# A metaformer layer on one core: the first layer norm by way of centred TensorE products, and a tail of eight groups

## The chip, the cores and the metric

The kernel runs on one core of a Trainium2 chip. The metric is the device time of one execution in microseconds (us); lower is better. The core has five engines that run their own instruction streams and meet at semaphores: TensorE (PE; PEld is its weight load), VectorE (DVE), ScalarE (ACT), GpSimd (POOL) and SyncE (SP), which here only issues transfers.

## The reference

The input x has the shape (2, 64, 64, 64), that is 8192 tokens of 64 channels. What is computed, shortened:

```python
def _ln_c(v, eps=1e-06):                     # over the channels
    m = jnp.mean(v, axis=1, keepdims=True); s = jnp.var(v, axis=1, keepdims=True)
    return (v - m) / jnp.sqrt(s + eps)

n = _ln_c(x)
a, b, g = n @ Wa + ba, n @ Wb + bb, sigmoid(n @ Wg + bg)
x = x + (g * einsum('bijk,bikl->bijl', a, b)) @ Wo + bo
t = tokens(x)                                # (8192, 64)
n = _ln_t(t)                                 # layer norm, eps 1e-5
p, idx = top_k(softmax(n @ router_w.T), 2)   # 8 experts, hidden width 682
gates = p / (sum(p) + 1e-9)
t = t + sum over the 2 picks of gate * (silu(n @ w1[e].T) * (n @ w3[e].T)) @ w2[e].T
```

All of it is in float32.

## The kernel before

**Start.** SP loads x in two halves of rows into `x_in` (in the buffer `arena`). DVE (L637) and ACT (L479) each copy one batch of a half into `x_pairs`, which pairs the two batches along the free dimension. TensorE transposes them (L927) so that partitions hold (batch, column) and the free dimension holds (row, channel). The rows are taken in four groups of 16 (1024 elements per partition), one group in two PSUM banks, `bank2(g)`.

**First layer norm.** ACT copies a transposed group from PSUM to `xt` (L482), which is also the residual of later. DVE sums it over the channels (L609) and makes the negated mean (L610). GpSimd adds it into `ln1` (L418, `centre`). ACT squares into the one buffer `squared` (L493, waits until DVE has read the group before), DVE sums the squares (L614). After the fourth group, one square root on ACT (L510) and one reciprocal on DVE (L652) serve all rows, and DVE scales the four groups (L654). Between its squares ACT copies the first four experts' transposed w1 and w3 from PSUM (L487), which TensorE transposes behind x (L945, L948). ACT loads the table of Sigmoid with a dummy activation (L511).

**Convolution.** TensorE then waits for the small weights, for `wa_p` (DVE, L648), for the four copied experts and for ACT; it centres the router weights (L975), and runs the products for a (L987) and the gate (L995) in four groups and for b (L1008). DVE and ACT empty PSUM (L516, L520, L661). Then come the other four experts' transposes, the a-b products (L1035), gating, the output product (L1046) and x1 = x + result (L676).

**Routing.** The second layer norm runs the same functions on x1, with GpSimd centring into `ln2`. Then come the logits, the two picks per token, and a sort of the picks by expert into 71 tiles of 256 rows. DVE writes `gather_idx` (L808) at its end.

**Loop.** GpSimd gathers each tile's rows (L436) and scatters each tile's results to `y_dram` (L442), two indirect transfers of each kind per tile. TensorE, ACT and DVE compute the tile's experts in between (L1100 to L1134).

**Tail.** When all is scattered, SP loads the two picks of every token back in four groups (L378, 512 KB each, pick 0 into `xt`, pick 1 into `g_mat`). `x1_back` was loaded earlier (L370). For each group DVE adds the picks (L905) and then the residual (L906). TensorE transposes back to channels (L1184), ACT and DVE each copy half (L588, L913), and SP stores two transfers per group (L384).

Order within an engine is the order in which the code is written, and each wait holds up what is behind it on that engine.

Of the kernel before, what the change touches and what calls it, by code (L numbers as in the profile page):

```python
# [61 lines left out]
def metaformer_kernel(nc, x, Wa, ba, Wb, bb, Wg, bg, Wo, bo, router_w, w1, w2, w3, out):  # L62
    with ExitStack() as ctx:
# [67 lines left out]
        squared = y_both  # L131
        ln2_t = [loop_mem[:, i * BANK:(i + 1) * BANK] for i in range(2)]
# [76 lines left out]
        s_wa = sem("a_weights_ordered")  # L209
        s_xt = sem("x_transposed")  # L210
        s_xc = sem("xt_copied")
# [55 lines left out]
        s_yin = [sem(f"picks_loaded{q}") for q in range(4)]  # L267
        s_sum = sem("picks_summed")
        s_ot = sem("out_transposed")
        s_oc_a = sem("out_copied_by_act")  # L270
        s_oc_v = sem("out_copied_by_dve")
# [20 lines left out]
        def span(buf, g):  # L292
            return buf[:, 8 * g:8 * g + 8, :].rearrange("p h c -> p (h c)")

# [7 lines left out]
        def _(sp):  # L302
# [70 lines left out]
            for j in range(UNROLL):  # L373
                sp.wait_ge(m_sc[j], (ROUNDS if j < LAST else ROUNDS - 1) * NQ * 16)
            for q in range(4):
                for k in range(K):
                    y_v = y_dram[k * N:(k + 1) * N, :].rearrange("(p h) c -> p h c", p=P)
                    sp.dma_start(group(y_in[k], q), group(y_v, q)).then_inc(s_yin[q], 16)  # L378
            for q in range(4):
                sp.wait_ge(s_oc_a, q + 1)  # L380
                sp.wait_ge(s_oc_v, q + 1)
                for half in range(2):
                    r0 = half * HH + q * 8
                    sp.dma_start(out[:, :, r0:r0 + 8, :].rearrange("b c h w -> c b (h w)"),  # L384
                                 y_out[half * C:(half + 1) * C, :, q * 8:q * 8 + 8, :].rearrange("c b h w -> c b (h w)")).then_inc(s_out, 16)
            sp.wait_ge(s_out, 4 * 2 * 16)

        @block.gpsimd
        def _(pool):
# [25 lines left out]

            def centre(src, dst, gr, base):
                pool.wait_ge(s_mean, base + gr + 1)
                g.tensor_tensor(group(dst, gr), group(src, gr), per_row_group(1, gr).unsqueeze(2).to_broadcast([P, GH, C]),  # L418
                                ALU.add).then_inc(s_cen, 1)
# [41 lines left out]
        def _(act):  # L461
# [27 lines left out]
            def squares(g, base):  # L489
                act.wait_ge(s_cen, base + g + 1)  # L490
                if base + g >= 1:
                    act.wait_ge(s_var, base + g)
# [714 lines left out]
```

## Time and profile before

| | before |
|---|---|
| median of three runs | 542.48 us (541.88 to 543.57) |
| the profiled execution | 541.26 us |
| its span, first to last instruction | 539.5 us |
| busy: PE, DVE, ACT, POOL | 425.8, 342.0, 225.6, 306.8 us |
| mean granted clock of TensorE | 0.902 |
| first a product (L987) | at 35.30 us |
| first gather (L436) | at 147.99 us |
| last scatter (L442) ends | at 514.5 us |

The span is the time between the first and the last instruction in the trace, and the execution's own time has 1.76 us around it. Busy times are sums over the span and say nothing of where an engine was waited for. The granted clock is a share of 2.4 GHz; its two levels are 0.5 (1.2 GHz) and 1.

### The profile page before, as it was taken

What the parts mean: (1) busy time and instruction counts of PE and PEld (TensorE: products, weight loads), DVE (VectorE), ACT (ScalarE), POOL (GpSimd) and SP (SyncE); (2) the same over time, 40 slices, a digit from 0 to 9 for tenths busy, and PEclk for the clock granted to TensorE, in tenths of its full rate; (3) what the DMA queues carried; (4) which work ended last, traced back from release to release, by engine and by line L of the source; (5) the groups of instructions that cost most, each with busy time, mean ns of one, the idle gap of its engine ahead of it and who ended that gap; (6) DMA issues with size and microseconds to landing.
All of it is one profiled execution on the core that took longest, in us unless ns stands there. A gap on an engine that the chain in (4) does not pass through costs nothing.

```text
span 539.5 us, 11462 instructions
## 1 busy us (share of the span) xinstructions
PE 425.8 (79%) x3804; PEld 316.5 (59%) x3804; DVE 342.0 (63%) x806; ACT 225.6 (42%) x489; POOL 306.8 (57%) x319
## 2 busy tenths in 40 slices
PE   0649979405559999999999999898989899889414
PEld 0515858304447777777777776666666676666213
DVE  1561278889937767666667676666666666656335
ACT  1655305693014444444444444434344343444101
POOL 5330004100077777777777777777777777777710
PEclk9959989555859999999999999999999999999855
DMA  8900001307065555444444554444344443557167
GB/s 176 221 16 2 29 28 60 123 0 330 16 212 144 172 173 174 168 166 165 167 164 151 172 171 169 149 151 169 126 172 145 156 165 129 173 128 261 43 253 221
DMA packets 47371, 78.37 MB, mean 145 GB/s; under 512 B 21040, under 2 KB 30256, under 8 KB 46960
## 3 DMA queue, kind: packets, MB, share of 16 engines
q1 hardware_dynamic: 36288, 63.29, 33.3%
q0 software_dynamic: 9344, 14.69, 11.3%
q10 hardware_dynamic: 1712, 0.04, 0.3%
q8 instruction: 15, 0.25, 0.2%
q14 instruction: 12, 0.10, 0.1%
HBM read 22.81 MB, written 13.30 MB: 67 GB/s over the span
## 4 chain that ended last, share of the span: by engine, by line
PE 42%; POOL 25%; DVE 10%; issue 10%; ACT 6%; DMA 4%; ACTq 1%; POOLq 0%; SPq 0%; DVEq 0%
PE ps L1121 17%; POOL y_rows_of_picks L442 12%; POOL loop_mem L436 11%; PE ps L1134 10%; ACT arena L543 3%; PE ps L1100 3%; DMA loop_mem<-token_rows,gather_idx 3%; PE ps L1106 2%; PE ps L1008 2%; PE ps L1124 2%; DVE g_mat L769 2%; PE ps L1046 2%; PE ps L995 2%; DVE arena L669 1%; DMA g_mat<-y_rows_of_picks 1%
## 5 line engine op out<-in xcount | busy, mean ns | idle before, releaser
L436 POOL DMA_INDIRECT loop_mem<-token_rows,gather_idx x142 | 140.1, 987 | 91.8 <-DVE gather_idx L808 48.8
L1121 PE MATMUL ps<-x_tile,w_ring 64*128 64x256 f32 x1420 | 174.7, 390 | 0.0
L442 POOL DMA_INDIRECT y_rows_of_picks<-loop_mem,scatter_idx x142 | 140.2, 987 | 43.3 <-issue 39.6
L840 DVE TENSOR_TENSOR a_mat<-loop_mem,ps 128x512 f32<-128x512 f32 x142 | 97.7, 688 | 97.6 <-ACT loop_mem L558 93.9
L1121 PEld LDWEIGHTS ps<-x_tile,w_ring 64*128 64x128 f32 x1420 | 132.7, 188 | 40.3 <-issue 27.2
L558 ACT ACTIVATE loop_mem<-ps 128x512 f32<-128x512 f32 x142 | 84.8, 597 | 98.3 <-PE ps L1121 98.3
L1134 PE MATMUL ps<-a_mat,w_ring 128*64 128x256 f32 x852 | 107.6, 388 | 0.0
L568 ACT COPY y_both<-ps 128x256 f32<-128x256 f32 x71 | 26.4, 372 | 119.3 <-PE ps L1134 119.3
L1134 PEld LDWEIGHTS ps<-a_mat,w_ring 128*64 128x64 f32 x852 | 54.8, 136 | 32.4 <-issue 10.7
L1100 PE MATMUL ps<-ident,loop_mem 128*128 128x128 f32 x142 | 31.1, 301 | 27.1 <-DMA loop_mem<-token_rows,gather_idx 27.1
L823 DVE COPY x_tile<-ps 128x256 f32<-128x256 f32 x71 | 30.1, 424 | 24.6 <-PE ps L1106 19.5
L418 POOL TENSOR_TENSOR g_mat<-a_mat,stat 128x1024 f32<-128x1024 f32 x4 | 7.6, 1901 | 55.4 <-DVE stat L610 55.4
L1100 PEld LDWEIGHTS ps<-ident,loop_mem 128*128 128x128 f32 x142 | 14.6, 143 | 37.5 <-issue 27.7
L1084 PE MATMUL ps<-g_mat,a_mat 128*128 128x142 bf16 x128 | 14.1, 284 | 22.1 <-DVE g_mat L769 22.1
L851 DVE TENSOR_REDUCE loop_mem<-ps 128x128 f32<-128x256 f32 x71 | 29.5, 415 | 2.5 <-PE ps L1106 2.5
L843 DVE TENSOR_TENSOR a_mat<-loop_mem,ps 64x256 f32<-64x256 f32 x71 | 30.0, 423 | 1.0
L1124 PEld LDWEIGHTS ps<-x_tile,w_ring 64*128 64x128 f32 x284 | 27.8, 189 | 3.3
L560 ACT ACTIVATE loop_mem<-ps 128x256 f32<-128x256 f32 x71 | 27.3, 384 | 4.6 <-PE ps L1124 0.7
L842 DVE TENSOR_TENSOR a_mat<-loop_mem,ps 128x256 f32<-128x256 f32 x71 | 29.2, 411 | 0.0
L1106 PE MATMUL ps<-ident,y_both 128*128 128x128 f32 x142 | 27.3, 274 | 1.1 <-ACT y_both L568 1.1
L1124 PE MATMUL ps<-x_tile,w_ring 64*128 64x128 f32 x284 | 27.8, 273 | 0.0
L1084 PEld LDWEIGHTS ps<-g_mat,a_mat 128*128 128x128 bf16 x128 | 12.6, 156 | 23.6 <-DVE g_mat L769 23.6
(167 smaller groups left out, 440.8 us busy)
## 6 DMA issues: line engine op xcount, KB each, us to landing
w_ring<-w_all SPq DMA_DIRECT2D x71, 384.0 KB
w_ring<-w_all SPq DMA_DIRECT2D x71, 192.0 KB
token_rows<-arena SPq DMA_DIRECT2D x1, 4352.0 KB, 12.4
loop_mem<-L_ffn_w_dram SPq DMA_DIRECT2D x16, 160.0 KB
loop_mem<-token_rows,gather_idx POOLq DMA_INDIRECT x142
y_rows_of_picks<-loop_mem,scatter_idx POOLq DMA_INDIRECT x142
arena<-x_dram SPq DMA_DIRECT2D x4, 512.0 KB, 8.2
x_rows<-a_mat SPq DMA_DIRECT2D x1, 2048.0 KB, 6.3
```

What stands on the lines that cost most here:

```text
L436: g.indirect_dma_start(x_rows[j][:, q, :], None, rows_dram, bass.IndirectOffsetOnAxis(ap=gather_idx[:, t, q:q + 1], axis=0)).then_inc(m_x[ ...
L442: g.indirect_dma_start(y_dram, bass.IndirectOffsetOnAxis(ap=scatter_idx[:, t, q:q + 1], axis=0), y_rows[j][:, q * C:(q + 1) * C], None).th ...
L558: a.activation(silu_buf[p], ps[:, 2 * p, :], ACT.Silu).then_inc(m_s, 1)
L823: v.tensor_copy(x_tile[j % RING][:, :], ps[:, 7, 0:TILE]).then_inc(m_xc, 1)
L840: v.tensor_tensor(h, silu_buf[p], ps[:, 2 * p + 1, :], ALU.mult).then_inc(m_hd, 1)
L843: v.tensor_tensor(h[0:TP, TILE:2 * TILE].rearrange("p (i n) -> p i n", i=2), silu_buf[p][0:TP, TILE:2 * TILE].rearrange("p (i n) -> p i n" ...
L851: v.reduce_sum(y_added[j % 2].rearrange("p (q c) -> p q c", q=NQ), ps[:, 7, TILE:2 * TILE].rearrange("p (q i c) -> p q c i", q=NQ, i=2), a ...
L1100: ins = t_.transpose(ps[:, 7, q * P:(q + 1) * P], x_rows[j][:, q, 0:2 * C], ident[:, :])
L1106: ins = t_.transpose(ps[:, 7, TILE + q * P:TILE + (q + 1) * P], y_halves[j % 2][:, q * P:(q + 1) * P], ident[:, :])
L1121: ins = t_.matmul(ps[:, bank, c % 2 * TILE:(c % 2 + 1) * TILE], w13_ring[j % RING][k, c * P:(c + 1) * P], x_tile[j % RING][k, :], start=Tr ...
L1124: ins = t_.matmul(ps[:, bank, TILE:TILE + HALF], w13_ring[j % RING][k, TAIL_AT:W13], x_tile[j % RING][k, half * HALF:(half + 1) * HALF], s ...
L1134: ins = t_.matmul(ps[half, 6, 0:TILE], w2_ring[jb % RING][:, c, :], h_buf[jb % 2][c // 2][:, c % 2 * TILE:(c % 2 + 1) * TILE], start=c < 2 ...
```

## The change

**First layer norm.** DVE alone copies both batches of the first half of x, and batch 0 of the second; ACT keeps batch 1 of the second. TensorE multiplies a group by the centring matrix `centre_c` (identity minus 1/64 within each batch's channels, which was there for the router weights), so that the centred values stand in PSUM (`x_centred`). ACT squares them from there into one of four buffers (`squares_of`), DVE sums, ACT takes the square root of that group alone, and DVE takes the reciprocal and scales from PSUM into `ln1`. The plain transposes that the residual needs (`x_transposed`) follow in the same banks when they come free; three of them wait for scaled groups. GpSimd's centring and DVE's sums of the first layer norm are gone. The second layer norm keeps its order, with the four buffers. ACT loads the Sqrt table at the start and again ahead of the second four experts' copies. DVE's copy of `wa_p`, with its wait for all conv matrices, moves ahead of the first variance. The four experts' copies come behind the layer norm on ACT. GpSimd's zeroing of `w2_all` moves ahead of the second layer norm.

**Tail.** The picks are loaded in eight groups, pick 0 by SP and pick 1 by ACT (256 KB each). TensorE multiplies `x1_back` by the identity into all eight PSUM banks as soon as they are free, and adds the summed picks on top. DVE makes one add per group, ACT all copies; the last two stores are half as large.

The diff, without declarations and most of what is removed:

```diff
+        squares_of = [arena[:, i * GH * C:(i + 1) * GH * C] for i in (0, 2, 1, 3)]
...
+        def load_picks(eng, k, n):
+            y_v = y_dram[k * N:(k + 1) * N, :].rearrange("(p h) c -> p h c", p=P)
+            eng.dma_start(span(y_in[k], n), y_v[:, 8 * n:8 * n + 8, :].rearrange("p h c -> p (h c)")).then_inc(s_yin[n], 16)
+        CENTRED_AT, PLAIN_AT = (0, 1, 3, 2), (2, 0, 1, 3)
...
+            all_scattered(sp)
+            for n in range(8):
+                load_picks(sp, 0, n)
+            def store_rows(n0, n1):
+                sp.wait_ge(s_oc, n1)
                 for half in range(2):
-                    r0 = half * HH + q * 8
-                    sp.dma_start(out[:, :, r0:r0 + 8, :].rearrange("b c h w -> c b (h w)"),
-                                 y_out[half * C:(half + 1) * C, :, q * 8:q * 8 + 8, :].rearrange("c b h w -> c b (h w)")).then_inc(s_out, 16)
-            sp.wait_ge(s_out, 4 * 2 * 16)
+                    r0, r1 = half * HH + 4 * n0, half * HH + 4 * n1
+                    sp.dma_start(out[:, :, r0:r1, :].rearrange("b c h w -> c b (h w)"),
+                                 y_out[half * C:(half + 1) * C, :, 4 * n0:4 * n1, :].rearrange("c b h w -> c b (h w)")).then_inc(s_out, 16)
+            for q in range(3):
+                store_rows(2 * q, 2 * q + 2)
+            store_rows(6, 7)
+            store_rows(7, 8)
+            sp.wait_ge(s_out, 5 * 2 * 16)
...
+            pool.wait_ge(s_xp, 3)
+            g.memset(w2_all[:, :, :, :], 0.0).then_inc(s_const, 1)
+            for gr in range(LN_GROUPS):
+                pool.wait_ge(s_mean, gr + 1)
+                g.tensor_tensor(group(ln2, gr), group(x1, gr), per_row_group(1, gr).unsqueeze(2).to_broadcast([P, GH, C]),
                                 ALU.add).then_inc(s_cen, 1)
-            for gr in range(LN_GROUPS):
-                centre(xt, ln1, gr, 0)
-            g.memset(w2_all[:, :, :, :], 0.0).then_inc(s_const, 1)
-            for gr in range(LN_GROUPS):
-                centre(x1, ln2, gr, LN_GROUPS)
...
+            act.wait_ge(s_eps, 1)
+            a.activation(table[:, :], eps[:, 0:1], ACT.Sqrt)
...
+            def square(g, src):
+                a.activation(squares_of[g], src, ACT.Square).then_inc(s_sq, 1)
+            def deviation_of(g):
+                act.wait_ge(s_var, g + 1)
+                a.activation(per_row_group(3, g), per_row_group(2, g), ACT.Sqrt, bias=eps[:, 0:1], scale=1.0 / C).then_inc(s_std, 1)
+            def centred_square(g):
+                act.wait_ge(s_xn, g + 1)
+                square(g, bank2(CENTRED_AT[g]))
+            def plain_copy(g):
+                act.wait_ge(s_xt, g + 1)
+                a.copy(group(xt, g).rearrange("p h c -> p (h c)"), bank2(PLAIN_AT[g])).then_inc(s_xc, 1)
+            centred_square(0)
+            act.wait_ge(s_x[1], 32)
+            a.copy(x_pairs[:, HH // 2:HH, 1, :], x_in[:, 1, HH // 2:HH, :]).then_inc(s_xpa, 1)
+            deviation_of(0)
+            centred_square(1)
+            plain_copy(0)
+            deviation_of(1)
+            centred_square(2)
+            plain_copy(1)
+            deviation_of(2)
+            centred_square(3)
+            plain_copy(2)
+            deviation_of(3)
+            plain_copy(3)
...
-            for g in range(LN_GROUPS):
-                squares(g, 0)
-                if g < SE - 1:
-                    w13_copies([g])
-            w13_copies([SE - 1])
-            act.wait_ge(s_var, LN_GROUPS)
-            a.activation(per_row(3), per_row(2), ACT.Sqrt, bias=eps[:, 0:1], scale=1.0 / C).then_inc(s_std, 1)
+            w13_copies(range(0, SE))
...
+            all_scattered(act)
+            for n in range(8):
+                load_picks(act, 1, n)
+            for n in range(8):
+                act.wait_ge(s_ot, n + 1)
+                a.copy(y_out[:, :, 4 * n:4 * n + 4, :].rearrange("p b h w -> p h b w"),
+                       ps[:, n, :].rearrange("p (h b w) -> p h b w", h=4, b=B)).then_inc(s_oc, 1)
...
+            dve.wait_ge(s_x[0], 32)
+            for b in range(B):
+                v.tensor_copy(x_pairs[:, 0:HH // 2, b, :], x_in[:, b, 0:HH // 2, :]).then_inc(s_xp, 1)
             dve.wait_ge(s_wp, N_MATRIX * 16)
             v.tensor_copy(wa_p[:, :].rearrange("p (h a) -> p a h", a=2), wa_s[:, :].rearrange("p (a h) -> p a h", a=2)).then_inc(s_wa, 1)
+            def normalised(g):
+                dve.wait_ge(s_std, g + 1)
+                link(v.reciprocal(per_row_group(3, g), per_row_group(3, g)))
+                v.tensor_tensor(group(ln1, g), bank2(CENTRED_AT[g]).rearrange("p (h c) -> p h c", c=C),
+                                per_row_group(3, g).unsqueeze(2).to_broadcast([P, GH, C]), ALU.mult).then_inc(s_ln1, 1)
+            variance(0, 0)
+            dve.wait_ge(s_x[1], 32)
+            v.tensor_copy(x_pairs[:, HH // 2:HH, 0, :], x_in[:, 0, HH // 2:HH, :]).then_inc(s_xp, 1)
+            normalised(0)
+            for g in range(1, LN_GROUPS):
+                variance(g, 0)
+                normalised(g)
             dve.wait_ge(s_rwc, 1)
...
-            def add_picks(q):
-                dve.wait_ge(s_yin[q], 32)
-                if q == 0:
-                    dve.wait_ge(s_x1bk, 16)
-                link(v.tensor_tensor(group(y_in[0], q), group(y_in[0], q), group(y_in[1], q), ALU.add))
-                v.tensor_tensor(group(y_in[0], q), group(y_in[0], q), group(x1_back, q), ALU.add).then_inc(s_sum, 1)
-            add_picks(0)
-            for q in range(4):
-                if q + 1 < 4:
-                    add_picks(q + 1)
-                dve.wait_ge(s_ot, 2 * q + 2)
-                v.tensor_copy(y_out[:, :, 8 * q + 4:8 * q + 8, :].rearrange("p b h w -> p h b w"),
-                              ps[:, (2 * q + 1) % 4, :].rearrange("p (h b w) -> p h b w", h=4, b=B)).then_inc(s_oc_v, 1)
+            for n in range(8):
+                dve.wait_ge(s_yin[n], 32)
+                v.tensor_tensor(span(y_in[0], n), span(y_in[0], n), span(y_in[1], n), ALU.add).then_inc(s_sum, 1)
...
+            def x_centred(g):
                 for i in range(GH // 2):
-                    ins = t_.transpose(bank2(g)[:, i * P:(i + 1) * P],
+                    ins = t_.matmul(bank2(CENTRED_AT[g])[:, i * P:(i + 1) * P],
+                                    x_pairs[:, g * GH // 2 + i, :, :].rearrange("p b w -> p (b w)"), centre_c[:, :], start=True, stop=True)
+                ins.then_inc(s_xn, 1)
+            def x_transposed(g):
+                for i in range(GH // 2):
+                    ins = t_.transpose(bank2(PLAIN_AT[g])[:, i * P:(i + 1) * P],
                                        x_pairs[:, g * GH // 2 + i, :, :].rearrange("p b w -> p (b w)"), ident[:, :])
                 ins.then_inc(s_xt, 1)
+            pe.wait_ge(s_rwk, 3)
+            pe.wait_ge(s_xp, 2)
+            x_centred(0)
+            x_centred(1)
+            x_transposed(0)
+            pe.wait_ge(s_xp, 3)
+            pe.wait_ge(s_xpa, 1)
+            x_centred(2)
+            pe.wait_ge(s_xc, 1)
+            x_centred(3)
+            for g in range(1, LN_GROUPS):
+                pe.wait_ge(s_ln1, g)
+                x_transposed(g)
...
+                        pe.wait_ge(s_xc, (2, 3, 3, 4)[e])
+                        if e == 2:
+                            pe.wait_ge(s_ln1, 4)
...
+            def back_to_channels(src, n, first):
+                for i in range(4):
+                    ins = t_.matmul(ps[:, n, i * P:(i + 1) * P], src[:, 8 * n + 2 * i:8 * n + 2 * i + 2, :].rearrange("p h c -> p (h c)"),
+                                    ident[:, :], start=first and i == 0, stop=not first and i == 3)
+                return ins
+            pe.wait_ge(s_x1bk, 16)
             for n in range(8):
-                if n % 2 == 0:
-                    pe.wait_ge(s_sum, n // 2 + 1)
-                if n >= 4:
-                    if n % 2 == 0:
-                        pe.wait_ge(s_oc_a, n // 2 - 1)
-                    else:
-                        pe.wait_ge(s_oc_v, n // 2 - 1)
-                for i in range(4):
-                    src = y_in[0][:, 8 * n + 2 * i:8 * n + 2 * i + 2, :].rearrange("p h c -> p (h c)")
-                    ins = t_.transpose(ps[:, n % 4, i * P:(i + 1) * P], src, ident[:, :])
-                ins.then_inc(s_ot, 1)
+                if n == 6:
+                    pe.wait_ge(m_ys, NT)
+                elif n == 7:
+                    pe.wait_ge(m_ya, NT)
+                back_to_channels(x1_back, n, True)
+            for n in range(8):
+                pe.wait_ge(s_sum, n + 1)
+                back_to_channels(y_in[0], n, False).then_inc(s_ot, 1)
```

## Rows read from the trace of the kernel before

**Rows 1.** The page's costliest groups: the scatters; busy, mean, idle before, releaser

```profile
L442 POOL DMA_INDIRECT y_rows_of_picks<-loop_mem,scatter_idx x142 | 140.2, 987 | 43.3 <-issue 39.6
```

**Rows 2.** Timeline, GpSimd: first gather and last scatter (start us, us, engine, line)

```profile
147.99 1.05 POOL L436 DMA_INDIRECT loop_mem<-token_rows,gather_idx  x1 [48.84 <-DVE gather_idx L808]
...
513.54 0.96 POOL L442 DMA_INDIRECT y_rows_of_picks<-loop_mem,scatter_idx  x1 [0.30 <-issue]
```

**Rows 3.** Timeline of the start and of the second layer norm

```profile
7.88 0.58 POOL L412 DMA_DIRECT2D wo_d<-L_conv_Wo_dram  x1
...
8.90 0.69 DVE L637 COPY a_mat<-arena 128x1024 f32<-128x1024 f32 x1 [2.80 <-DMA arena<-x_dram]
...
10.61 1.28 ACT L479 ACT_TABLE_LOAD   x1 [10.61 <-issue]
...
13.09 3.65 PE L927 MATMUL ps<-ident,a_mat 128*128 128x128 f32 x16 [13.09 <-ACT a_mat L479]
...
18.88 1.94 PE L927 MATMUL ps<-ident,a_mat 128*128 128x128 f32 x16 [2.14 <-ACT a_mat L479]
...
20.71 0.76 PE L945 MATMUL ps<-ident,loop_mem 128*128 128x128 f32 x5
...
21.79 1.07 ACT L493 ACTIVATE y_both<-arena 128x1024 f32<-128x1024 f32 x1
...
22.75 0.80 ACT L487 COPY w_all<-ps 128x768 f32<-128x768 f32 x1
...
22.89 1.22 DVE L614 TENSOR_REDUCE stat<-y_both 128x16 f32<-128x1024 f32 x1 [3.33 <-ACT y_both L493]
...
32.14 0.39 DVE L648 COPY wa_p<-w_ring 128x64 f32<-128x64 f32 x1
...
32.97 0.35 ACT L510 ACTIVATE stat<-stat,eps 128x64 f32<-128x64 f32 x1
...
33.45 0.54 DVE L652 RECIPROCAL stat<-stat 128x64 f32<-128x64 f32 x1
...
84.13 1.06 ACT L493 ACTIVATE y_both<-g_mat 128x1024 f32<-128x1024 f32 x1
```

**Rows 4.** Chain that ended last, 30 to 46 us (start us, us, what)

```profile
34.03 1.24 DVE arena L654
...
35.30 1.99 PE ps L987 x8
...
42.06 1.25 PE ps L995 x5
```

**Rows 5.** Windows: us, busy of PE, PEld, DVE, ACT, POOL, clock, DMA share, GB/s

```profile
24.60:32.70 8.10, 0.02 (x1) 0.00 (x0) 5.98 (x8) 5.86 (x7) 6.39 (x3) 0.69 0.40 90
32.70:41.00 8.30, 6.28 (x24) 2.33 (x26) 5.26 (x6) 3.62 (x7) 0.00 (x0) 0.50 0.00 0
```

**Rows 6.** Issue to landing of both loads of wo_d

```profile
DMA to landing us min/median/max: 8.0/8.2/8.4
```

**Rows 7.** Timeline of a later group's a and gate products

```profile
45.84 1.18 PE L987 MATMUL ps<-arena,wa_p 64*64 64x512 f32 x8
...
46.86 1.45 PE L995 MATMUL ps<-arena,wg_s 64*64 64x512 f32 x6
```

**Rows 8.** Timeline of the tail

```profile
515.85 0.33 SPq L378 DMA_DIRECT2D xt<-y_rows_of_picks  x1
...
521.07 1.22 DVE L905 TENSOR_TENSOR xt<-xt,g_mat 128x1024 f32<-128x1024 f32 x1 [14.06 <-DMA g_mat<-y_rows_of_picks]
...
532.47 1.97 PE L1184 MATMUL ps<-ident,xt 128*128 128x128 f32 x8 [1.02 <-DVE xt L906]
...
534.48 0.69 DVE L913 COPY a_mat<-ps 128x512 f32<-128x512 f32 x1 [1.46 <-PE ps L1184]
```

**Rows 9.** Windows of the tail, columns as in rows 5

```profile
524.00:526.00 2.00, 1.58 (x8) 1.18 (x6) 1.97 (x2) 0.59 (x1) 0.00 (x0) 0.50 1.03 422
...
536.00:538.00 2.00, 0.00 (x0) 0.00 (x0) 0.00 (x0) 0.00 (x0) 0.00 (x0) 0.50 0.93 265
```

More of the change, by code:

```diff
@@ L265, in metaformer_kernel @@
         m_tz = sem("tail_zeroed")
-        s_yin = [sem(f"picks_loaded{q}") for q in range(4)]
+        s_yin = [sem(f"picks_loaded{n}") for n in range(8)]
         s_sum = sem("picks_summed")
         s_ot = sem("out_transposed")
-        s_oc_a = sem("out_copied_by_act")
-        s_oc_v = sem("out_copied_by_dve")
+        s_oc = sem("out_copied")
         s_out = sem("out_stored")
@@ L474, in _ @@
             act.dma_start(bb_row[:, :], bb.partition_broadcast(P)).then_inc(s_wc, 16)
-            for q in range(2):
-                act.wait_ge(s_x[q], 32)
-                hs = slice(q * HH // 2, (q + 1) * HH // 2)
-                a.copy(x_pairs[:, hs, 1, :], x_in[:, 1, hs, :]).then_inc(s_xpa, 1)
-                for g in (2 * q, 2 * q + 1):
-                    act.wait_ge(s_xt, g + 1)
-                    a.copy(group(xt, g).rearrange("p h c -> p (h c)"), bank2(g)).then_inc(s_xc, 1)
+            def square(g, src):
[23 more added lines that the diff above has]
+            plain_copy(3)
             def w13_copies(experts):
@@ L487, in w13_copies @@
                     a.copy(w13_all[:, e, :], w13_bank(e)[:, 0:W13]).then_inc(s_wev, 1)
[L489 to L492, printed above, removed]
-                a.activation(squared.rearrange("p (h c) -> p h c", c=C),
-                             group(ln1 if base == 0 else ln2, g), ACT.Square).then_inc(s_sq, 1)
             def w2_copies(pr):
@@ L520, in _ @@
                     a.activation(span(g_mat, 2 * u + i), ps[:, 2 + i, :], ACT.Sigmoid, bias=bias[:, 1:2]).then_inc(s_gev, 1)
+            a.activation(table[:, :], eps[:, 0:1], ACT.Sqrt)
             w13_copies(range(SE, E))
@@ L531, in _ @@
                     a.copy(ln2_t[t % 2], ps[:, t % 2, :]).then_inc(s_l2c, 1)
-                squares(g, LN_GROUPS)
+                act.wait_ge(s_cen, g + 1)
+                square(g, group(ln2, g).rearrange("p h c -> p (h c)"))
             act.wait_ge(s_var, 2 * LN_GROUPS)
@@ L583, in _ @@
             y_copy(ROUNDS - 1, LAST, False)
-            for q in range(4):
-                act.wait_ge(s_ot, 2 * q + 1)
-                a.copy(y_out[:, :, 8 * q:8 * q + 4, :].rearrange("p b h w -> p h b w"),
-                       ps[:, (2 * q) % 4, :].rearrange("p (h b w) -> p h b w", h=4, b=B)).then_inc(s_oc_a, 1)
+            all_scattered(act)
[5 more added lines that the diff above has]
+                       ps[:, n, :].rearrange("p (h b w) -> p h b w", h=4, b=B)).then_inc(s_oc, 1)
         @block.vector
```

48 lines of the change are left out of this document (9 added, 39 removed).

## The prediction

> **What bounds the kernel now.** I read the page first, then the waits, the timeline of the start and of the tail, and the clock by stretches. The span has three parts. From 148 us to 514.5 us GpSimd issues 284 indirect transfers back to back, each 0.99 us with 0.30 us between two [rows 1]: 284 x 1.29 = 366 us, which is the whole distance between the first gather and the end of the last scatter [rows 2]. Nothing in that loop is touched, and it starts when the gather indices are written. So a microsecond won or lost ahead of 148 us moves the end by a microsecond, and the 25.0 us from 514.5 to 539.5 are a tail of their own. The change acts on the first 35 us and on this tail.
>
> **The start before.** DVE copies its half of x at 8.90, but the other half waits on ACT for a row of DMA issues and a table load from 10.61, so TensorE begins at 13.09 [rows 3]. Then every group goes PSUM, ACT, DVE, GpSimd, ACT, DVE in turn, and the scaling of all groups waits for one square root: the first scaled group is there at 35.27 (34.03 + 1.24), and TensorE, idle since about 24.6, starts the a products at 35.30 [rows 4, 5]. It starts them slowly: the granted clock is 0.50 from 32.7 to 41, after a stretch whose mean was 0.69 [rows 5]. The second group's gate products begin at 42.06 [rows 4]; from there the clock is high and the chain is TensorE's.
>
> **The start after, step by step.** Both copies are on DVE now: 8.90 + 2 x 0.69 = 10.3. ACT's table is loaded ahead of its DMA issues, where it was idle, at no cost. TensorE starts at 10.4 (the 0.14 us of the old start added). A transpose is one record, a float32 product two: a centred group is 16 records. Nothing in the trace shows this product; the nearest row is L927 with the same 128x128 loads and 128 columns, 16 records in 3.65 us at 13.09 and in 1.94 us at 18.88 [rows 3]. These are the ends, 0.228 and 0.121 us a record. I take the slow one for the first two groups, because they open TensorE's work, and the fast one from 18.8. The first group is centred at 14.1, squared at 15.2 (1.07, L493).
>
> Here the change adds a wait. DVE now waits for all conv matrices ahead of the first variance. The last is issued at 7.88 and lands 8.0 to 8.4 us later [rows 3, 6], 16.3, or 16.9 if that counts from the issue's end; with the 0.39 us copy the first variance starts at 16.7. Queued behind are the second x copy on DVE, and behind that TensorE's third group and ACT's first square root. Before, this wait stood at 32 us and cost nothing.
>
> From 16.7 on: variance 1.22, x copy 0.69, reciprocal of 16 columns (0.25, under the 0.54 for 64) [rows 3], scaling 1.22 as the reduce of this size (L654 had 1.24 [rows 4]; its source is PSUM now, which I take as no slower): ln1 group 0 at 20.2. A later group costs DVE 1.22 + 0.3 for ACT's square root (under the 0.35 of 64 columns) + 0.3 + 1.22 = 3.05. Group 1 is there at 23.25. In group 2 ACT is late: its square root stands behind the plain copy of group 1, which waits for a transpose behind the fourth centred group; by the durations that is 24.95 instead of 24.8. Group 2 is ready at 26.5, group 3 at 29.5, ACT's last plain copy at 29.0. The weight transposes (0.96 us an expert, L945 and L948) of experts 0 and 1 fit before that, 2 and 3 end at 31.5, ACT's last copy (0.80) at 32.3, and after the router product the a products start at **32.8 instead of 35.3: 2.5 us**. The bounds are 31.9 (matrices land at 15.9) and 35 (slow records in half of the stretch).
>
> Then the clock. TensorE now works from 26.4 to 31.5 right ahead of the a products, instead of resting for 8 us. With the fast rows, the a products of a group take 1.18 and its gate products about 1.9 (six records in 1.45) [rows 7], ACT's two sigmoids 1.27: the second group's gate products begin 4.2 us after the first a product, where it was 42.06 - 35.30 = 6.76 before. That is **2.5 us** more; nothing of it if the clock is low at 32.8. ACT's Sigmoid load ends at 33.8 (32.3 + 1.28 + 0.2), just when the first a products end, so it stays covered. Together 5.0 us (2.5 to 6.5).
>
> GpSimd loses four centrings of 1.9 us, which were on the chain, and its memset of w2_all moves to 18.6, beside DVE's work; it lay beside DVE's reduces before too. In the second layer norm ACT no longer waits for the buffer of squares and loads Sqrt early: neither was last there (DVE, then GpSimd's centring were), so nothing.
>
> **The tail.** Before, four pairs of 512 KB loads start at 515.85; the first pair is used at 521.07, and from then DVE is the bound, with two adds and a copy per group, 3.0 us, to 535.17 [rows 8]. The loads themselves run at about 420 GB/s with the engines full [rows 9]: 4.19 MB are through at 528.1. Now 16 loads of 256 KB come on two queues, to the same 16 engines. A group of eight rows (0.52 MB) then lands every 1.28 us, the first at about 519.8, the last at 528.8. DVE adds it in half of 1.22, 0.65 us, and is off the chain. TensorE adds 8 records per group onto the residual. Its 64 records for the residual itself fit between the last tile (506.3) and the loads at 0.121 us each (7.8 us), or nearly so at the slow pace (15.7 us, to 522, which would cost some 1.5 us). For the picks TensorE starts slow, at 0.246 us a record (8 in 1.97 us, [rows 8]): 1.97 us a group against loads every 1.28. Kept busy, it got the fast clock 5.9 us after 35.30 [rows 4, 5], so it is fast by 526.4 and ends its last group between 530.5 and 531.6. ACT's copy (0.6, against 0.69 of DVE's L913) ends at 532.2 at the latest; the old last copy ended at 535.17, 4.3 us before the end of the span. That would give 536.5 at once. A second limit is the stores: 2.1 MB at 265 GB/s, the rate of the last stores with the engines full [rows 9], are 7.9 us; they stand on SP's queue behind its loads, so from 528.1 they end at 536.0 or a little after. I take 536.2: **3.3 us** (bounds 1.5 and 4.5).
>
> **The sum.** 5.0 + 3.3 = 8.3 us off the profiled execution: span 539.5 - 8.3 = 531.2, and with the 1.76 us around it (541.26 - 539.5) 532.95. That execution was 1.22 us under the median of the runs shown, so 534.2 us.
>
> **The rivals.**
> *Slow products (ends slower).* Twice the records per group, in the place of transposes, all at 0.228: with the clock low from 10 to 33, centred groups of 3.65 us push each other; counting the same queue at that pace the a products start at 41.7 (+6.4), and in the tail 8 x 1.97 from 520.5 ends at 536.3, with copy and store 540.5 (+1). 542.5 + 7.4 = 549.9 us. It decides only if the low clock covers nearly all of 18.8 to 33; half of it gives about 35 to 37, and the tail pays that. Against it: L927's second row and L945 (5 in 0.76) were fast in the very same stretch. Chance 0.07.
>
> *Square and Sqrt in different tables.* The new order alternates them: if Square needs another table than Sqrt, each change costs a load of 1.28 us on ACT [rows 3], eight in the first layer norm, two per group on a chain of 3.05. ACT becomes the bound with 4.9 us per group; counted through, the a products start at 37.4. With the clock term and the tail, 542.5 + 2.1 - 2.5 - 3.3 = 538.8 us. For it: the trace never shows Square after Sqrt. Against it: Square runs at 21.79 under the table loaded at 10.61 for a copy, and at 84.13 under the Sigmoid table of L511, with no load of its own [rows 3], so it is in more than one. The Trainium skill (ScalarE: Activation LUTs, section "Table sets: the hidden batching unit") says to batch activations by set and to avoid alternating between sets; that speaks against this order wherever the two are not in one set. Chance 0.08.
>
> *Smaller transfers load more slowly.* If 256 KB loads with 2 KB per partition ran at the 265 GB/s of the stores, 4.19 MB would take 15.8 us, to 533.3; then add, products, copy and the old 4.3 us: 542, tail +2.5. With the start's gain, 540.0 us. For it: that stores rate, also 2 KB per run. Against it: those stores touch 64 partitions each, the loads 128. The Trainium skill (DMA: Bandwidth & Descriptors, section "Bandwidth") asks for transfers of 1 MiB or more; by that rule halving the 512 KB loads costs rate. In the trace the 512 KB ones run with full engines in a queue, which speaks for the rate of many queued transfers and not of one. Chance 0.10.
>
> *The start's gain doesn't arrive.* Something between 43 and 148 us is set by another thing than TensorE's chain, such as a weight load or the clock falling in a new place. Only the tail remains: 539.2 us. Chance 0.06.
>
> **How the numbers follow.** The forecast, both gains within their bounds (531.5 to 537.2), has 0.62. A better time than 531.5 has 0.04, other slow cases 0.03. The range runs from 531.5 to 540.0, which takes in the tables and the slow loads. A measurement of this kernel can tell about 0.3% (1.6 us) from no change. Slower by that: slow products and the rest, 0.09. Within it: edges of the slow loads and of the lost gain, 0.05. Faster: 0.86.
>
> **What would show it.** Right: first product at 10.4, first variance near 16.7, a products near 32.8 with the clock at 1.0, first gather near 143, POOL without pauses, last copy near 531.5. Wrong: table loads between squares and square roots; L927's successor at 0.228 after 19 us; picks landing more than 1.5 us apart; the stores ending the span more than 5 us after the last copy.

## The result and the profile after

| | before | after |
|---|---|---|
| median of four runs each | 543.0 us (541.88 to 543.57) | 534.69 us (534.19 to 538.44) |
| ratio, 95% interval | | 0.9864 (0.9816 to 0.9913) |
| profiled execution / span | 541.26 / 539.5 us | 534.31 / 532.5 us |
| mean granted clock | 0.902 | 0.934 |
| a products / second group's gate products | 35.30 / 42.06 | 33.36 / 37.56 |
| output products / first gather | 75.89 / 147.99 | 71.44 / 144.80 |
| end of last scatter / tail behind it | 514.50 / 25.0 | 510.73 / 21.8 |

The forecast was 534.2 us. The span lost 7.0 us: 3.19 ahead of the first gather, 0.58 in the loop and 3.23 in the tail. The timeline of the start of the changed kernel (start us, us, engine, line; x_centred is L937 now, x_transposed L943, a products L1018, gate L1026) answers [rows 3, 4]:

```profile
10.47 6.23 PE L937 MATMUL ps<-centre_c,a_mat 128*128 128x128 f32 x32 [10.47 <-DVE a_mat L662]
...
16.20 0.20 DVE L664 COPY wa_p<-w_ring 128x64 f32<-128x64 f32 x1 [5.88 <-DMA wo_d<-L_conv_Wo_dram]
16.31 1.21 DVE L640 TENSOR_REDUCE stat<-arena 128x16 f32<-128x1024 f32 x1
...
18.18 3.84 PE L937 MATMUL ps<-centre_c,a_mat 128*128 128x128 f32 x32 [0.61 <-DVE a_mat L674]
18.32 1.22 DVE L669 TENSOR_TENSOR arena<-ps,stat 128x1024 f32<-128x1024 f32 x1
...
20.71 0.31 ACT L493 ACTIVATE stat<-stat,eps 128x16 f32<-128x16 f32 x1 [1.03 <-DVE stat L640]
20.92 1.01 ACT L489 ACTIVATE arena<-ps 128x1024 f32<-128x1024 f32 x1
...
25.75 1.96 PE L943 MATMUL ps<-ident,a_mat 128*128 128x128 f32 x8 [1.98 <-DVE arena L669]
...
27.48 1.23 DVE L669 TENSOR_TENSOR arena<-ps,stat 128x1024 f32<-128x1024 f32 x1
27.51 1.27 PE L977 MATMUL ps<-ident,loop_mem 128*128 128x128 f32 x5
...
33.36 1.13 PE L1018 MATMUL ps<-arena,wa_p 64*64 64x512 f32 x8
...
37.56 1.50 PE L1026 MATMUL ps<-arena,wg_s 64*64 64x512 f32 x6 [0.40 <-ACT g_mat L541]
```

TensorE opens at 10.47 at 0.195 us a record and does its second 32 at 0.120. The trace gives a granted clock of 1.00 over both, but also over the 10 us before, in which TensorE does nothing; what slows the opening stays open. DVE stands still 5.88 us for the conv matrices, the first scaled group is there at 19.54 and the last at 28.71. Square and square root follow each other on ACT with no table load between (L493, L489). At 25.75 the eight transposes take 1.96 us, where 16 had taken 1.91 at 21.86. The windows of the same trace (us, busy of PE, PEld, DVE, ACT, POOL, clock, DMA share, GB/s) say why:

```profile
24.00:25.70 1.70, 0.00 (x0) 0.00 (x0) 1.48 (x3) 1.70 (x3) 0.00 (x0) 1.00 0.90 202
25.70:29.10 3.40, 3.35 (x15) 2.92 (x15) 2.60 (x3) 1.58 (x3) 0.00 (x0) 0.51 0.64 143
...
33.36:41.00 7.64, 7.24 (x87) 3.50 (x90) 0.17 (x1) 6.03 (x10) 0.00 (x0) 1.00 0.00 0
...
69.10:71.40 2.30, 0.00 (x0) 0.00 (x0) 2.26 (x2) 0.00 (x0) 0.00 (x0) 0.73 0.02 7
71.40:76.70 5.30, 5.26 (x6) 2.19 (x7) 2.15 (x3) 0.00 (x0) 0.00 (x0) 0.50 0.00 0
```

Two rests of TensorE matter, 1.98 us before 25.75 (it waits for DVE's scaling) and 2.36 us before 71.44 (for DVE's gating): both times its clock is at the lower level, 1.2 GHz, when it goes on. From 33.36 to 41 it is high, where [rows 5] had 0.50. The timeline of the output products, the first gather and the last scatter:

```profile
71.44 7.30 PE L1077 MATMUL ps<-arena,wo_d 128*128 128x512 f32 x10 [2.36 <-DVE arena L693]
...
144.80 1.05 POOL L446 DMA_INDIRECT loop_mem<-token_rows,gather_idx  x1 [48.78 <-DVE gather_idx L832]
...
509.76 0.97 POOL L452 DMA_INDIRECT y_rows_of_picks<-loop_mem,scatter_idx  x1 [0.30 <-issue]
```

Ten output products took 5.99 us before and 7.30 now. The same place in the kernel before, its timeline and its window:

```profile
75.89 5.99 PE L1046 MATMUL ps<-arena,wo_d 128*128 128x512 f32 x10 [2.38 <-DVE arena L669]
```

```profile
75.80:78.60 2.80, 2.71 (x3) 1.17 (x4) 0.63 (x2) 0.00 (x0) 0.00 (x0) 0.50 0.00 0
```

Here part of the start is given back: 4.50 us were won at the second gate products (42.06 - 37.56), 3.19 are left at the gather, and the difference of 1.31 is that of the output products.

The timeline of the tail answers [rows 8], its windows [rows 9]:

```profile
512.08 4.02 ACTq L303 DMA_DIRECT2D g_mat<-y_rows_of_picks  x8
...
516.07 0.69 DVE L927 TENSOR_TENSOR xt<-xt,g_mat 128x512 f32<-128x512 f32 x1 [12.67 <-DMA g_mat<-y_rows_of_picks]
516.82 5.80 PE L1207 MATMUL ps<-ident,xt 128*128 128x128 f32 x32 [7.06 <-DVE xt L927]
517.47 0.69 DVE L927 TENSOR_TENSOR xt<-xt,g_mat 128x512 f32<-128x512 f32 x1 [0.71 <-DMA g_mat<-y_rows_of_picks]
...
521.25 9.08 SPq L393 DMA_DIRECT2D out_dram<-a_mat  x10
...
525.83 0.69 DVE L927 TENSOR_TENSOR xt<-xt,g_mat 128x512 f32<-128x512 f32 x1 [0.36 <-DMA g_mat<-y_rows_of_picks]
...
527.77 0.58 ACT L614 COPY a_mat<-ps 128x512 f32<-128x512 f32 x1 [0.47 <-PE ps L1207]
```

```profile
516.00:520.00 4.00, 3.18 (x15) 3.18 (x16) 2.02 (x3) 0.58 (x1) 0.00 (x0) 0.50 1.02 370
...
522.00:526.00 4.00, 3.41 (x26) 2.84 (x25) 2.24 (x4) 1.98 (x4) 0.00 (x0) 1.00 1.05 392
...
528.00:530.00 2.00, 0.00 (x0) 0.00 (x0) 0.00 (x0) 0.36 (x1) 0.00 (x0) 1.00 0.92 240
```

DVE's add waits for a transfer each time and is no longer the bound; the adds stand 1.36 us apart from the third to the seventh. The DMA engines are full at 370 to 392 GB/s (from 521.25 on with the stores among it), and the span ends 4.15 us after the last copy (before: 4.3).

### The profile page after: what moved, and what is told of

Read it like the earlier page. It is cut to its first block, busy times and chain, and to the rows that moved or that the text cites. A ratio compares the mean times of both kernels' runs of the same rounds, so it can differ in the third digit from the quotient of the medians.

```text
span 532.5 us, 11777 instructions
## 1 busy us (share of the span) xinstructions
PE 440.7 (83%) x3964; PEld 333.8 (63%) x3964; DVE 330.6 (62%) x798; ACT 226.6 (43%) x496; POOL 298.6 (56%) x315
## 4 chain that ended last, share of the span: by engine, by line
PE 42%; POOL 26%; issue 9%; DVE 8%; DMA 7%; ACT 5%; ACTq 1%; POOLq 0%; DVEq 0%
PE ps L1152 16%; POOL y_rows_of_picks L452 12%; POOL loop_mem L446 12%; PE ps L1165 10%; ACT arena L566 4%; DMA loop_mem<-token_rows,gather_idx 3%; PE ps L1131 3%; PE ps L1077 2%; DMA g_mat<-y_rows_of_picks 2%; PE ps L1137 2%; PE ps L1039 2%; DMA wo_d<-L_conv_Wo_dram 2%; PE ps L1155 1%; DVE arena L693 1%; PE ps L1026 1%
## 5 line engine op out<-in xcount | busy, mean ns | idle before, releaser
L581 ACT ACTIVATE loop_mem<-ps 128x512 f32<-128x512 f32 x142 | 84.8, 597 | 98.0 <-PE ps L1152 98.0
```

The lines of the kernel that those rows point to most:

```text
L581: a.activation(silu_buf[p], ps[:, 2 * p, :], ACT.Silu).then_inc(m_s, 1)
```

## The experiments

Each kernel was measured with the kernel before on the same chip. The tail is counted from the end of the last scatter to the end of the span. "a", "gate", "o" and "gather" are the starts of the a products, the second group's gate products, the output products and the first gather.

**One part at a time.** `tail_only` is the kernel before with the new tail, `start_only` the changed kernel with the old one.

> The kernel before with the new tail alone. Theory (two separate gains; the tail's is bound by its transfers): the last scatter ends at 514.5 as before, and the tail from there takes 21.8 us as after the change instead of 25.0: span 536.3, ratio to before 0.994. Rival (the new tail is faster only because the kernel comes to it in another state): tail of 25 us, ratio 1.000.

> The changed kernel with the old tail. Theory: the second group's gate products begin at 37.6 and the first gather at 144.8, as after the change, and the tail takes 25.0 us: span 535.7 to 536.3, ratio 0.993. Rival (the gain of the start is lost by the end of the loop): the last scatter ends near 514, span 539.

`tail_only`: ratio 0.995 (0.992 to 0.998), a at 35.59, gather 146.39, tail 22.0 us. `start_only`: 0.9891 (0.9846 to 0.9935), a at 31.91, gate 36.11, gather 144.75, tail 25.0 us. The tail goes with the one part and the start with the other; neither needs the other. Which edit of the start brings the a products forward (the copies on DVE, the centring on TensorE or the square root by group) is not shown, as no run takes them apart. `start_only` won 5.95 us at the gate and 3.24 at the gather. Of the 2.71 us between, 0.62 went ahead of its output products and 0.88 in them, at the low clock, in 6.87 us. The other 1.21 went behind them, where the clock fell with no rest at all, while TensorE worked on router products of 16 columns and on transposes:

```profile
84.00:86.00 2.00, 2.00 (x19) 2.00 (x19) 1.68 (x3) 1.50 (x3) 1.15 (x1) 0.87 0.00 0
86.00:88.00 2.00, 2.00 (x12) 2.00 (x11) 1.97 (x4) 1.54 (x2) 0.75 (x1) 0.50 0.00 0
```

And `tail_only`, whose start is the old one, reached the gather 1.6 us earlier than the profile before: its ten output products, at 75.79, took 4.56 us. So the same code meets a high or a low clock there.

**The clock ahead of the a products.** The old kernel, with TensorE kept busy in its idle stretch by transposes of the identity into a bank that nobody reads:

```diff
             w13_transposes(range(0, SE))
+            pe.wait_ge(s_wev, 1)
+            for i in range(56):
+                t_.transpose(ps[:, 1, TILE:TILE + P], ident[:, :], ident[:, :])
```

> The kernel before, with 56 transposes of the identity into an unused part of PSUM bank 1 behind the first experts' transposes, so that TensorE works until about 31.5 instead of resting from 24.6 to 32.7. They add work whose result nobody reads. Theory (half of the start's gain is the clock alone): a products still at 35.3, granted clock 1.0 there instead of 0.5, second group's gate products at 39.5 instead of 42.06, first gather up to 2.5 us earlier unless the clock falls elsewhere: span 537 to 538.3. Rival (ACT's sigmoids, not the clock, set 42.06): no change, 539.5.

Ratio 0.9989 (0.9962 to 1.0016), a at 35.35, gate 41.24. Of the theory's 2.5 us between a and gate only 0.87 came (5.89 for 6.76), and the windows show that the test was not clean:

```profile
32.00:35.30 3.30, 0.37 (x2) 0.30 (x2) 2.56 (x6) 2.93 (x4) 0.61 (x1) 1.00 0.00 0
35.30:36.50 1.20, 1.15 (x10) 0.46 (x12) 1.20 (x2) 0.00 (x0) 0.00 (x0) 0.88 0.00 0
36.50:40.00 3.50, 3.50 (x18) 1.05 (x14) 2.20 (x2) 1.34 (x3) 0.00 (x0) 0.55 0.00 0
```

The transposes ended before 32, and in the 3.3 us up to 35.3 TensorE did two records. It began fast, and the clock fell about a microsecond later. So a second kernel filled the whole stretch, with 68 transposes there and 16 more behind the router weights' product:

```diff
-            for i in range(56):
+            for i in range(68):
                 t_.transpose(ps[:, 1, TILE:TILE + P], ident[:, :], ident[:, :])
...
             t_.matmul(ps[:, 4, 0:2 * E], centre_c[:, :], rw_d[:, :], start=True, stop=True).then_inc(s_rwc, 1)
+            for i in range(16):
+                t_.transpose(ps[:, 1, TILE:TILE + P], ident[:, :], ident[:, :])
```

> The kernel before with 68 transposes of the identity into a bank that nobody reads behind the transposes of the gate weights, and 16 more behind the router weights' product, so that TensorE has no rest between about 24 and 35.3 us (the earlier try left one of 3.3 us, and the clock fell at 36.4). Theory (the second group's gate products come late only because TensorE rested ahead of the a products): a products at 35.3 as before, clock 1.00 from there to the second gate products, which start at about 35.35 + 4.2 = 39.5 instead of 42.06; the first gather at 105 to 106 us behind them, 144.2 to 145.4; span 2 to 3 us under the kernel before's 539.5. Rival (the clock falls there for another reason): second gate products at 41.2 to 42.1 again, and no gain.

Ratio 0.9952 (0.9928 to 0.9976). Its timeline (a products are L992, gate L1000), then its windows:

```profile
34.97 1.13 PE L992 MATMUL ps<-arena,wa_p 64*64 64x512 f32 x8 [0.31 <-DVE arena L654]
...
39.17 1.50 PE L1000 MATMUL ps<-arena,wg_s 64*64 64x512 f32 x6 [0.40 <-ACT g_mat L520]
```

```profile
24.50:35.00 10.50, 9.78 (x91) 9.34 (x90) 7.87 (x12) 7.81 (x10) 6.41 (x3) 1.00 0.32 72
35.00:41.00 6.00, 5.60 (x41) 1.86 (x42) 3.33 (x3) 3.69 (x6) 0.00 (x0) 1.00 0.00 0
```

From a to gate it took 4.20 us, as in the changed kernel (37.56 - 33.36 = 4.20) and not 6.76. Nothing but work without a result was added. The clock term of the prediction is thus shown by itself: TensorE's rest before the a products cost the old kernel 2.56 us, and the ratio of 0.9952 is 2.6 us too. The first gather came at 143.83, earlier than expected, because in this execution the ten output products took 4.56 us as well, behind a rest that nothing filled.

**The rest ahead of the output products.** The changed kernel with 20 such transposes:

```diff
+            for i in range(20):
+                t_.transpose(ps[:, 7, 0:P], ident[:, :], ident[:, :])
             pe.wait_ge(s_gd, 8)
```

> The changed kernel, with 20 transposes of the identity into PSUM bank 7 between the last products of a and b and the output products, where TensorE rests from 69.1 to 71.4 after the change. They add work whose result nobody reads. Theory (1.3 us of the start's gain was given back because the clock fell in this pause and stayed low until 76.7): clock 1.0 from 71.4 on, the second half of x1 about 2 us earlier, first gather at 142.8 instead of 144.8: span 530.5. Rival (DVE or ACT is the bound there, or the loss lies elsewhere): first gather within 0.3 us of 144.8, span 532.5.

Ratio 0.9848 (0.9811 to 0.9885). Its windows and its output products:

```profile
23.80:25.60 1.80, 0.00 (x0) 0.00 (x0) 1.50 (x3) 1.80 (x4) 0.00 (x0) 1.00 1.00 222
...
67.70:75.00 7.30, 7.18 (x35) 4.50 (x35) 5.83 (x8) 0.00 (x0) 0.49 (x1) 1.00 0.00 0
```

```profile
70.19 4.56 PE L1080 MATMUL ps<-arena,wo_d 128*128 128x512 f32 x10
```

The output products run at the full clock, and from o to the gather it is 70.68 us instead of 73.36. In this execution the earlier rest was there too, 1.98 us, but the clock stayed at 1.00 behind it, and a came at 31.97. The same rest was followed by 0.51 in the first profile of the changed kernel, above. Two more executions of the changed kernel show the spread:

> The changed kernel once more, beside the others on this chip. Theory (the spread of its executions is TensorE's clock falling or not falling in two pauses, the 1.9 us behind the third transposes at 23.8 and the 2.3 us ahead of the output products): the a products begin at 31.9 or 33.4, and the output products' first group of records takes 4.6 to 7.3 us; the time from the first output product to the first gather is 70.7 to 74.2 us accordingly; total 530 to 538.5 us. Rival (the loop's pace spreads): the time from first gather to last scatter differs by over 2 us between executions.

> The changed kernel as it is, beside these. Theory: a products between 31.9 and 34.3 and a first gather between 141 and 146.2 by where the clock falls, 366 us from the first gather to the end of the last scatter, a tail of 21.8 us; median 532.5 to 535, 1.3 to 1.7% under the kernel before.

`after_again` (0.9832, 0.9773 to 0.9892) had a at 34.30, gate 39.86, gather 146.19 (a later than either value expected: the clock fell near 27 us and stayed low past the a products); `after_third` (0.9827, 0.9791 to 0.9862) had a at 32.16, gate 37.89, gather 144.17. Here the eight transposes at 25.74 were fast (1.09 us), and the clock had fallen by the a products (L1018 in 1.99 us, where the first profile had 1.13), behind a rest of 0.98 us. The 14 runs of this kernel lie between 530.8 and 538.4 us. From the first gather to the end of the last scatter all profiles of all kernels took 365.8 to 367.4 us.

**All rests filled.** In addition to the 20: 14 transposes in the layer norm's rest and 7 ahead of the router weights' product.

```diff
             for g in range(1, LN_GROUPS):
+                if g == 3:
+                    pe.wait_ge(s_xc, 2)
+                    for i in range(14):
+                        t_.transpose(ps[:, 0, 0:P], ident[:, :], ident[:, :])
                 pe.wait_ge(s_ln1, g)
...
             w13_transposes(range(0, SE))
+            pe.wait_ge(s_wev, 1)
+            for i in range(7):
+                t_.transpose(ps[:, 0, 0:P], ident[:, :], ident[:, :])
```

> The changed kernel with TensorE's three rests ahead of the output products filled with transposes of the identity: 14 in the pause at 23.8 to 25.7 us, 7 ahead of the router weights' product, 20 ahead of the output products. Theory (what differs between executions of the changed kernel is whether the clock falls in these rests): a products at 31.9, second gate products at 36.1, output products at 70.1 in 4.6 us, first gather at 140.8, span about 529.1, and runs closer together than the changed kernel's 530.8 to 538.4. Rival (the spread comes from elsewhere, the loop on GpSimd say): same spread, median 534 to 535.

Ratio 0.9791 (0.976 to 0.9821), 530.73 us; its six runs lie between 530.30 and 531.77, where the six of `after_third` on the same chip lie between 530.88 and 534.52. a at 32.02, gate 36.21, gather 140.98, span 528.5. Its windows:

```profile
23.90:25.70 1.80, 1.77 (x15) 1.54 (x15) 1.56 (x3) 1.80 (x3) 0.00 (x0) 1.00 0.57 124
25.70:32.00 6.30, 5.99 (x45) 4.79 (x45) 2.52 (x3) 4.81 (x8) 0.00 (x0) 1.00 0.41 92
...
70.20:75.00 4.80, 4.79 (x14) 2.35 (x15) 3.45 (x5) 0.00 (x0) 0.47 (x1) 1.00 0.00 0
```

With these three rests filled the median falls by 2.84 us against `after_third`, and the runs lie within 1.5 us of each other instead of 3.6: that much of the time and of the spread came with the rests.

**The wait for wa_p.** The wait and the copy (L664) moved behind the layer norm, ahead of the wait for the centred router weights; first alone, then on top of the filled rests.

```diff
-            dve.wait_ge(s_wp, N_MATRIX * 16)
-            v.tensor_copy(wa_p[:, :].rearrange("p (h a) -> p a h", a=2), wa_s[:, :].rearrange("p (a h) -> p a h", a=2)).then_inc(s_wa, 1)
...
                 normalised(g)
+            dve.wait_ge(s_wp, N_MATRIX * 16)
+            v.tensor_copy(wa_p[:, :].rearrange("p (h a) -> p a h", a=2), wa_s[:, :].rearrange("p (a h) -> p a h", a=2)).then_inc(s_wa, 1)
             dve.wait_ge(s_rwc, 1)
```

> The changed kernel with DVE's wait for the conv matrices and the copy behind it moved back behind the layer norm. Theory (the wait holds up the first variance by 1.0 us, from 15.3 to 16.3): first variance at 15.3, ln1 group 0 ready at 18.5 instead of 19.5, a products 0.5 to 1.0 us earlier at the same clock (31.0 to 31.4 with a high clock throughout). Rival (another wait takes its place: the second half of x, or ACT's square): first variance at 16 or later, a products not earlier.

> The same, and the wait for wa_p with its copy taken from between the layer norm's first steps to behind them. Theory (the wait for wa_p stands on the chain and costs what VectorE stands still for it, 1.0 us): the groups of the layer norm 1.0 us earlier, a products at 30.9, second gate products at 35.1, first gather at 139.8, span about 528.1. Rival (the a products wait for the copies of the gate weights on ScalarE as well, so little is won): a products at 31.6 to 31.9 and a span within 0.3 us of the run without the move.

Alone: 0.9887 (0.9818 to 0.9956). The first variance began at 15.25 instead of 16.31, but the clock fell behind the rest, and a came at 32.28, gate at 38.14. The total can't tell it. On top of the filled rests it can: 529.8 us (529.26 to 530.13), ratio 0.977 (0.974 to 0.9801), no run as slow as the fastest without the move. The timeline:

```profile
31.02 1.14 PE L1025 MATMUL ps<-arena,wa_p 64*64 64x512 f32 x8
...
139.83 1.05 POOL L446 DMA_INDIRECT loop_mem<-token_rows,gather_idx  x1 [48.78 <-DVE gather_idx L832]
```

1.00 us earlier at the a products, 1.15 at the gather, 0.93 in the median. The added wait of the change cost 1 us.

**The tail.** `one_queue` gives all 16 loads to SP. `tail_held` puts 26 products with zeros ahead of the picks' products, so that TensorE meets the first picks after work.

```diff
             for n in range(8):
                 load_picks(sp, 0, n)
+                load_picks(sp, 1, n)
...
-            all_scattered(act)
-            for n in range(8):
-                load_picks(act, 1, n)
```

```diff
                 back_to_channels(x1_back, n, True)
+            pe.wait_ge(m_tz, 1)
+            for i in range(26):
+                t_.matmul(ps[:, 0, 0:H], ident[:, :], zeros[:, :], start=False, stop=False)
             for n in range(8):
```

> The changed kernel with all 16 loads of the picks on SP's queue. Theory (the tail is bound by bytes through the same 16 engines): a group still lands every 1.3 to 1.4 us, the tail takes 21.5 to 22.2 us from the last scatter, ratio to the changed kernel 0.999 to 1.002. Rival (the second queue is what makes the tail faster): groups land every 1.5 us or more, since 16 issues of 0.45 us stand behind one another, tail 23 us or more.

> The changed kernel, with 26 products of zeros added to the residual in PSUM while TensorE waits for the picks; they add nothing to the result. Theory (transfers bound the tail, TensorE catches up by itself): clock 1.0 at the first picks, their products take 0.97 us instead of 1.9, the first store starts some 1.5 to 2 us earlier, the end comes 0 to 0.5 us earlier. Rival (the slow clock at the first three groups sets the end): 1.5 us or more earlier.

`one_queue`: 0.9865 (0.9794 to 0.9936), which the spread of the start blurs; its tail is 23.0 us against 21.8. The timeline of its adds:

```profile
520.27 0.69 DVE L925 TENSOR_TENSOR xt<-xt,g_mat 128x512 f32<-128x512 f32 x1 [12.29 <-DMA g_mat<-y_rows_of_picks]
523.78 0.69 DVE L925 TENSOR_TENSOR xt<-xt,g_mat 128x512 f32<-128x512 f32 x1 [2.82 <-DMA g_mat<-y_rows_of_picks]
...
531.83 0.69 DVE L925 TENSOR_TENSOR xt<-xt,g_mat 128x512 f32<-128x512 f32 x1 [0.61 <-DMA g_mat<-y_rows_of_picks]
```

Its first issue is at 516.80, so the last add stands 15.0 us behind it, 13.8 in the changed kernel (512.06 to 525.83). The second group is the late one (6.98 us after the first issue, 5.41 in the changed kernel); from there the groups come 1.35 us apart, as with two queues. So the rival's tail of 23 us came, but from the one late group and not from a slower pace. This is one execution, of 540.22 us, the longest of this kernel's four. Against the changed kernel's profile the second queue is worth 1.2 us; over the nine profiles with two queues the tail goes from 21.7 to 22.4 us, and the second group stands 5.2 to 5.4 us behind the first issue in all of them. The Trainium skill (DMA: Bandwidth & Descriptors, section "Issuing engines are not separate DMA queues") says that issuing on several engines saves only the time of the issues; the trace agrees, since the 16 issues stretch over 8.3 us on one queue and 4 on two, and the pace of the later groups is the same.

`tail_held`: 0.9885 (0.9849 to 0.9921), tail 22.0 us. The clock did not hold: the zeros ended at 514.75, TensorE rested 1.28 us, and the first picks' products were no faster (the third copy stands 4.85 us behind the first product, 4.82 in the changed kernel). Its windows:

```profile
514.80:516.00 1.20, 0.00 (x0) 0.00 (x0) 0.69 (x1) 0.00 (x0) 0.00 (x0) 1.00 1.04 368
516.40:519.40 3.00, 3.00 (x16) 2.91 (x14) 1.15 (x2) 0.58 (x1) 0.00 (x0) 0.50 1.01 373
```

So this run doesn't decide between its theory and its rival. The changed kernel's own trace does: from 522.81 on each group's products begin 0.20 us after TensorE fell idle, released by DVE's add, and the adds of the fourth to the seventh group each wait 0.66 us for a transfer, so TensorE had caught up long before the end. The chain of waits of the changed kernel shows what is last:

```profile
515.07 9.69 DMA g_mat<-y_rows_of_picks
...
524.78 0.70 DVE xt L927
...
525.52 2.23 PE ps L1207 x16
...
527.77 0.58 ACT a_mat L614
```

## Why the prediction was right, and where not

**The start up to the a products: right, mis-sized.** First product 10.47 (10.4), the wait for wa_p to 16.20 and the first variance at 16.31 (16.7), scaled groups 0.7 to 0.8 us earlier than forecast. Undisturbed, this gives 31.9 to 32.0 (`start_only`, `after_held`, `after_no_rest`), the better bound and not the 32.8, though the copy of `wa_p` began at 16.20 and that bound had taken matrices at 15.9. The step that failed is "the fast one from 18.8": the clock can fall in the rest at 23.8, and then 15 records take 3.35 us and a comes at 33.36; in `after_again` it fell a little later and a came at 34.30. The 32.8 lies between the cases by accident.

**The clock term of 2.5 us: right.** 4.20 us from a to gate where the clock is high, 2.56 less than before, shown by `before_no_rest`. The condition, "nothing of it if the clock is low at 32.8", was needed: in `after_third` it is 5.73, in `after_again` 5.56.

**"From there the clock is high and the chain is TensorE's": failed.** The clock is not high all through, and the chain is TensorE's only in part: DVE's gating stands on it ahead of the output products, and from 88.4 us on (84.8 after the change) it runs over ACT, DVE and GpSimd to the gather. The output products stand behind a rest of 2.4 us in both kernels, and the prediction didn't read the windows there. The clock ran low from 75.8 to 78.6 in the profile before and from 71.4 to 76.7 in the one after. So 4.50 us became 3.19. This also missed a gain: `after_held` and `after_no_rest`, with this rest filled, reach the gather 7.0 to 7.1 us before the old kernel's profile.

**The tail of 3.3 us: right, 3.23,** and 22.0 in `tail_only` (3.0). Groups landed 1.36 us apart (1.28), and the first was there 4.0 us after the first issue, as taken. TensorE's clock was at 1.00 from 521 on, within 4.2 us of its first picks (5.9 taken). The two limits that the prediction held against each other, copy plus 4.3 us and the stores behind the loads, both gave about the same end; the stores ran beside the loads from 521.25 on, and the last copy set the end. Loads set the pace, as the adds' waits show.

**The sum.** 8.3 us were forecast for the span, 7.0 came. The median was hit all the same (534.69 against 534.2), because the profile before lay 1.2 us under its median and the one after only 0.4. Two misses of about a microsecond nearly cancelled, which is luck. Three sums of the prediction don't come out of their own terms: the slow loads' 533.3 with add, products, copy and 4.3 us give at most 540.8 and not 542, the slow products' 536.3 with copy and 4.3 us give 541.2 and not 540.5, and the two lower bounds (2.5 and 1.5) give 538.5 and not 537.2. The measured time lies well under all of them.

**The rivals.** No table load stands between Square and Sqrt. The slow product decided nothing: 0.195 us a record at first, 0.120 from 18.18. The low clock from 10 to 33 that this rival supposed is not what came: the records were fast from 18.18 to 23.8. Loads of 256 KB kept 370 to 392 GB/s, well above the 265 that the rival took, and somewhat below the 422 of [rows 9]. The rule of the Trainium skill (DMA: Bandwidth & Descriptors, section "Bandwidth") to ask for 1 MiB or more shows here at most as 1.36 us a group for 1.28. The rival "the start's gain doesn't arrive" named the right mechanism, the clock falling in a new place, but as all or nothing: it took 1.3 of 4.5 us.

**Left open.** Why the clock falls in one execution and not in the next after rests of the same length isn't settled. Nor is why the output products, where the rest ahead of them was left, took 6.25 us or more in all seven profiles with the new start, and 4.56 in three of four with the old one; if that isn't chance, the new start brings it on. The Trainium skill (TensorE: Matmul & The Clock Gate, section "Part 1: The HAM clock gate (the "warmup" mystery)") says that the throttled state is the default, that activity releases it and that the number of slow products varies from run to run of one kernel; on the last the traces here agree, with ten output products at 7.30, 6.25 and 6.26 us in three executions of the changed kernel.

## What to carry to other kernels

When an edit moves work ahead of a chain on TensorE, price the clock too: here 2.56 of the 4.50 us that the start won at the gate products came from TensorE working right ahead of them, and transposes without a use, written into a free bank, gave the same to the old kernel. Read the windows at every rest of the chain down to 1 us, not only where the edit is; each is a place where time won can be given back, and where the runs of one kernel part. A wait moved ahead of a chain costs what it stands still there, even when the transfer was issued 8 us before: place it in front of its own user.

## What had not been expected of the hardware

TensorE's clock fell after rests of only 1.0 to 2.4 us (0.98 in `after_third`, 1.28 in `tail_held`, 1.98 and 2.36 in the changed kernel's first profile), in some executions and not in others, and in `start_only` once with no rest. Transposes of the identity kept it at 1.00: 68 of them filled 24.5 to 32.1 us in `before_no_rest`, and there was no fall up to 41. They cost nothing on the chain where TensorE was waiting for DVE anyway: 0.11 to 0.14 us each, with a at 34.97 there (35.30 without them).
